# Rotary products of the second attention: full-height matmuls of two heads against 64-row matmuls of one head

## The diff under test

A product of `rope` takes one head: 64 rows of `rot` as weights and 77 columns of `krbd`, partitions 0 to 63 for `a = 0` and 64 to 127 for `a = 1`. The two halves write to two PSUM banks, `2c` and `2c + 1`. For that the columns of `wr` are laid out anew on loading, in four transfers where there was one, so that the lower half of a projected pair is a head of the first bank and the upper half one of the second. There are 32 products in a tile where there were 16. As a group now writes to both banks of its pair, `rope(0)` stands behind `project(2)`, just before `rope(1)`, and `rope(2)` stands behind `transpose_tile`, just before `rope(3)`.

```diff
-CW = 17
+CW = 20
@@
-            sp.dma_start(wr[:].rearrange("c q r -> c (q r)"), io["L1_xattn_w_q_rope"]).then_inc(c_w, 16)
+            for c in range(2):
+                for a in range(2):
+                    h0 = RD * (HC * c + HC // 2 * a)
+                    sp.dma_start(wr[:, NP2 // 2 * c:NP2 // 2 * (c + 1), RD * a:RD * a + RD],
+                                 io["L1_xattn_w_q_rope"][:, h0:h0 + HC // 2 * RD].rearrange("c (s r) -> c s r", r=RD)).then_inc(c_w, 16)
@@ def rope(g):
                     for q in range(2):
+                        at_k = LK * (2 * (g % 2) + q)
                         for w in range(2):
-                            last = nc.tensor.matmul(ps[:, g, 2 * LK * q:2 * LK * (q + 1)], rot[:, g, w, q, :],
-                                                    krbd[:, w, v].rearrange("p a k -> p (a k)"),
-                                                    start=False, stop=q == 1 and w == 1, skip_group_check=True)
+                            for a in range(2):
+                                r = slice(RD * a, RD * a + RD)
+                                last = nc.tensor.matmul(ps[:, g // 2 * 2 + a, at_k:at_k + LK], rot[r, g, w, q, :], krbd[r, w, v, a, :],
+                                                        start=False, stop=w == 1, skip_group_check=True)
@@ def body(i, u):
                     nope(0)
                     project(1)
                     nope(1)
+                    project(2)
                     rope(0)
-                    project(2)
                     rope(1)
                     nope(2)
@@
                     project(3)
                     nope(3)
-                    rope(2)
                 if live(i, u + 2):
                     transpose_tile(i, u + 2)
                 if live(i, u + 1):
+                    rope(2)
                     rope(3)
```

## The computation

```python
kv_c = kv @ w_kv_comp
qc = q @ w_q_down                                   # 96 wide
q_nope = (qc @ w_q_up).reshape(b, lq, H, HD)
q_rope = _rope((qc @ w_q_rope).reshape(b, lq, H, R), jnp.arange(lq)[None, :, None])   # R = 64
k_nope = (kv_c @ w_k_up).reshape(b, lk, H, HD)
k_rope = _rope(kv_c @ w_k_rope, jnp.arange(lk)[None, :])      # one for all heads
scores = (jnp.einsum('bqhd,bkhd->bhqk', q_nope, k_nope) + jnp.einsum('bqhr,bkr->bhqk', q_rope, k_rope)) * scale
attn = softmax(where(good, scores, neg))
out = (einsum('bhqk,bkhd->bqhd', attn, v).reshape(b, lq, H * HD)) @ w_out
```

## Where the time went without the edit

| | |
|---|---|
| time, median of 3 runs | 732.24 us (729.36 to 737.4) |
| the profiled execution: time, span | 730.02 us, 728.2 us |
| PE busy (share of the span) | 666.1 us (91%) |
| PE weight loads (PEld) | 580.7 us (80%) |
| VectorE (DVE) | 490.8 us (67%) |
| ScalarE (ACT) | 249.5 us (34%) |
| GpSimd (POOL) | 208.0 us (29%) |
| mean granted TensorE clock | 0.946 of full speed |

### One profiled run, no edit

One profiled execution on the slowest core, in us unless ns is written; L12 is line 12 of the kernel. 1 busy time (PEld: TensorE's weight loads), 2 busy tenths in 40 slices (PEclk: granted clock), 3 DMA queues, 4 the chain that ended last, 5 costly groups with the idle time before them and its releaser, 6 DMA issues.

```text
span 728.2 us, 13401 instructions
## 1 busy us (share of the span) xinstructions
PE 666.1 (91%) x4404; PEld 580.7 (80%) x4405; DVE 490.8 (67%) x1271; ACT 249.5 (34%) x713; POOL 208.0 (29%) x241
## 2 busy tenths in 40 slices
PE   7599999887987999999987899999999997999996
PEld 7498888754976777777766799999999996777775
DVE  5867677456642554554559788777887775788785
ACT  1256565424343323233341233333233332323322
POOL 0610110060004322322105444545445444212211
PEclk9599999859799999999997999999999998999999
DMA  8960000022112101101130000000000000000000
GB/s 260 320 177 2 1 2 2 1 65 72 51 65 95 43 29 36 43 22 43 22 116 2 1 2 1 1 1 1 2 2 1 1 1 1 14 23 15 23 23 22
DMA packets 24442, 29.23 MB, mean 40 GB/s; under 512 B 4836, under 2 KB 22278, under 8 KB 23878
## 3 DMA queue, kind: packets, MB, share of 16 engines
q1 hardware_dynamic: 20405, 21.34, 9.4%
q0 software_dynamic: 1872, 5.11, 2.5%
q10 hardware_dynamic: 2112, 2.10, 0.9%
HBM read 24.35 MB, written 4.19 MB: 39 GB/s over the span
## 4 chain that ended last, share of the span: by engine, by line
PE 75%; DVE 11%; issue 5%; ACT 4%; DMA 2%; POOL 2%; SPq 0%; DVEq 0%; POOLq 0%; ACTq 0%
PE ps L1525 15%; PE ps L1690 9%; PE ps L1616 8%; PE ps L1594 8%; PE ps L1344 5%; PE ps L1518 4%; PE ps L1603 3%; PE ps L1609 3%; PE ps L1375 3%; PE ps L1317 2%; PE ps L1334 2%; ACT part L756 1%; PE ps L1584 1%; DMA x<-in_x 1%; PE ps L1481 1%
## 5 line engine op out<-in xcount | busy, mean ns | idle before, releaser
L1525 PE MATMUL ps<-w,work 128*128 x468 | 122.0, 388 | 6.8 <-ACT work L654 6.5
L1011 DVE TENSOR_TENSOR work<-ps,b 128x256 f32<-128x256 f32 x117 | 49.6, 424 | 75.1 <-PE ps L1525 75.1
L1525 PEld LDWEIGHTS ps<-w,work 128*128 128x128 f32 x468 | 81.2, 192 | 18.7 <-issue 9.8
L466 POOL DMA_INDIRECT lg_all<-xn_dram,tok_i x39 | 37.1, 951 | 152.9 <-PE ps L1518 87.6
L654 ACT ACTIVATE work<-ps 128x256 f32<-128x256 f32 x117 | 44.8, 383 | 101.1 <-PE ps L1518 101.1
L1616 PE MATMUL ps<-krbd,rot 128*128 128x154 f32 x512 | 78.1, 296 | 1.5 <-DVE rot L1104 1.5
L1616 PEld LDWEIGHTS ps<-krbd,rot 128*128 128x128 f32 x512 | 70.9, 191 | 2.2 <-DVE rot L1104 2.2
L494 POOL TENSOR_TENSOR pc<-pc,pmax 128x616 f32<-128x616 f32 x32 | 39.0, 1217 | 56.0 <-DVE pmax L1116 56.0
L490 POOL TENSOR_TENSOR pc<-pc,psm 128x616 f32<-128x616 f32 x32 | 39.7, 1241 | 43.4 <-DVE psm L1124 43.4
L1206 DVE SCALAR_TENSOR_TENSOR acc<-ps,gates,acc 128x256 f32<-128x256 f32 x96 | 46.1, 480 | 3.5 <-PE ps L1690 1.5
L1594 PE MATMUL ps<-vw_hi,pcT_hi 128*128 128x256 f32 (+1 forms) x160 | 47.9, 299 | 0.0
(11 more groups left out here) (250 smaller groups left out, 1532.6 us busy)
## 6 DMA issues: line engine op xcount, KB each, us to landing
w<-in_L_ffn_w SPq DMA_DIRECT2D x6, 1024.0 KB
b<-in_L_ffn_b SPq DMA_DIRECT2D x3, 1024.0 KB, 4.4
x<-in_x ACTq DMA_DIRECT2D x4, 512.0 KB, 9.0
xn_dram<-payload SPq DMA_DIRECT2D x16, 128.0 KB, 1.7
we<-in_L_ffn_We SPq DMA_DIRECT2D x2, 1024.0 KB, 6.6
out<-y SPq DMA_DIRECT2D x16, 128.0 KB, 1.7
trig<-in_c_trig SPq DMA_DIRECT2D x1, 1024.0 KB, 10.9
b<-in_L_xattn_w_out SPq DMA_DIRECT2D x1, 1024.0 KB, 12.5
```

The lines of the kernel that those rows point to most:

```text
L1011: nc.vector.tensor_tensor(h0[:, s], ps[:, s, D:2 * D], b0[:, l, bass.ds(e, 1), :].squeeze(1), ALU.add).then_inc(sB["l_sb"], 1)
L1525: last = nc.tensor.matmul(ps[:, s, D:2 * D], hT[:, s, m, :], w0[:, bass.ds(e, 1), l, m, :].squeeze(1), start=m == 0, stop=m == DK - 1)
```

## Measured

Slower: a run takes 0.8% more time than it did.

| | before | after |
|---|---|---|
| time, median of 17 runs each | 730.47 us (727.46 to 737.55) | 736.2 us (733.87 to 741.75) |
| ratio, 95% interval | | 1.008 (1.0052 to 1.0107) |
| profiled execution: time, span | 730.02 us, 728.2 us | 735.49 us, 733.7 us |
| mean granted TensorE clock of it | 0.946 | 0.934 |

The account below looks back on a forecast made before the run. TensorE alone was taken to set the pace of the second attention; 10.9 us saved on rotary records less 8.3 us for changes of the array's shape left a gain of about 3 us: 727 us, range 717 to 738.

Parts of the forecast that it names:

- the sum: Second attention, 16 tiles: 10.9 us saved on rotary records less 8.3 us for shape changes, a gain of about 3 us.
- the two halves of the array run side by side: Rotary products, 64 records a tile: halves overlap, so 32 x 0.11 = 3.52 us a tile, 0.68 us less than before.
- The price of a change of the array's shape: Around rotary blocks: 0.13 us extra per change, four changes a tile, 0.52 us a tile, 8.3 us in all.
- the exit assumed alike: Leaving a rotary block costs what entering does, 0.13 us; cheaper exits would bring a gain of up to 7 us.
- the steady part alone decides: Second attention: what the rotary blocks gain or lose per tile, over 16 tiles, is gained or lost at the end.
- VectorE has slack: Second attention: VectorE has slack and TensorE alone sets the pace; no size given.
- the finer load of the weights lies ahead of its use: Loading of the weights in finer transfers: it lies far ahead of its use; no size given.

## Afterwards

### Why the prediction was wrong

The main cause: at the start of the attention the kernel with 64-row products leaves TensorE at half clock for longer, and in the steady tiles these products save less than the changes of the array's shape cost. The first makes the start 3.80 us longer in the traces, with a mean granted clock of 0.63 for 0.92; against two other kernels that have full-height products in the first tiles (26.22 and 26.45 us, 0.78) it is 2.2 to 2.4 us. The second makes a tile 0.09 us longer (13.07 us for 12.98), 1.4 us over 16 tiles. With full-height products in the first two tiles alone, the excess over the kernel before fell from 5.7 us to 2.1 us. That the measured 736.2 us still lies in the stated 717 to 738 us is owed to the width of the range: the sum has the wrong sign.

- That the two halves of the array run side by side was forecast at 0.11 us for a pair of records, and held. The 32 weight loads of a block start within 1.67 us, 0.054 us apart, so 64 records cost 3.45 us a tile where 3.52 us were forecast. This is the profile's timeline of weight loads of the kernel after:

```profile
488.44 1.86 PEld L1623 LDWEIGHTS ps<-krbd,rot 64*128 64x128 f32 x32
490.38 0.19 PEld L1613 LDWEIGHTS ps<-an_hi,qc_hi 96*128 96x128 f32 x1
```

  (1.86 - 0.19) / 31 = 0.054 us, and the first full-height load behind the block starts 490.38 - (488.44 + 1.67) = 0.27 us after the last 64-row one.
- The price of a change of the array's shape was taken as 0.13 us, from one entry in the first attention, with the exit assumed alike. This step failed in size: in the kernel after, the chain shows 4.27 - 3.45 = 0.82 us a tile for four changes, about 0.20 us each, and with four blocks in a tile in place of two the tile grew by 0.66 us, 0.164 us a change. At 0.13 us the sum was a gain of 0.16 us a tile; at 0.20 us the 0.75 us saved (4.20 - 3.45) become a loss of 0.07 us, and the tiles measure a loss of 0.09 us. At 0.164 us a tile would still gain 0.09 us, so the two readings of the price differ by as much as is at stake, and the measured tile agrees with the chain. Over 16 tiles that turns 2.6 us gained into 1.4 us lost, about 4 us of the 8.7 us between the sum's gain of 3 us and the measured loss of 5.7 us. The Trainium skill ("TensorEngine Tiling (Array Packing)", Tiling Modes, Key Properties) says that changing the tiling mode drains the engine; the traces agree in that a change costs time, 0.16 to 0.20 us.
- That the steady part alone decides was the step that failed outright. The clock was not in the sum at all. The kernel before enters the attention at 0.50 and is at 1.00 from 393 us; the kernel after stayed at 0.50 until about 408 us, while its records kept TensorE busy in 27.51 of 28.62 us. The kernel with 64-row products in four blocks of a tile instead of two repeats it (29.55 us, 0.64). With full-height products put back in the first two tiles, the start took 26.45 us at 0.78, and the kernel before with only the new order of the products 26.22 us at 0.78 and was no slower (ratio 0.9997), so it is not the order. In the traces of both the clock fell once more in the first tile and was back 7 us later.

  When extra products had brought the clock up beforehand, the kernels before and after took the same 11.19 us for the first tile's products; then the clock fell in the one with 64-row products, stayed at 0.50 for 24 us, and the next stretch took 19.01 us for 13.74. Which property of the 64-row products matters, their height, their 77 columns or the changes of shape beside them, was not tested apart. A slow clock does not need them: with all rotary products of a tile moved into one late block, TensorE ran 96-row products alone at the start, was busy in 6.80 of 6.80 us and stayed at 0.50.

  The Trainium skill ("TensorE: Matmul & The Clock Gate", Part 1) has the gate follow how busy the engine has been; the trace agrees where full-height products run, with the kernel before at 1.00 from 393 us, 0.8 us after its first rotary products, and differs at the start with 64-row blocks, with 18.00 busy us of 18.00 and a clock of 0.50; the measurement decides. In the steady tiles 64-row blocks ran at 1.00 throughout, so they do not bring a full clock down there.
- That VectorE has slack and the finer load of the weights lies ahead of its use held: the 13 steady tiles are TensorE's from end to end (169.86 busy us of 169.86).

What stays open: of the 1.75 us behind the 13 tiles, about 0.3 us goes with the steady cost of the last tiles, and most of the rest with a clock of 0.50 in a part of the last product of weights and values, 4.76 us for 3.56. The idle time ahead of it is the same in both (3.66 us). The clock also fell there in the kernel before with only the new order (5.09 us), so 64-row products are not needed for it; in the two traces with the old order and full-height products it did not (3.56 us). What decides it stays open.

### What to carry to other kernels

Splitting a matmul into half-height products pays only by what its weights or columns leave, so set that gain per block (here 1.05 us for 0.86 us of records in a group) against two changes of the array's shape, some 0.16 to 0.20 us each, and ask whether a block is long enough. Then look at what runs where TensorE starts at half clock: a form that is as fast at full clock can stay at the slower level for longer, so read the granted clock of the start apart from the steady tiles. A move that joins blocks must leave the engine that reads them its early start: one block in place of two cost 8%, as the mask came late, TensorE waited 2.27 us in a tile, and its clock fell to 0.90 on average.

### What the runs showed of the hardware that was not expected

A TensorE that is busy in every record is not thereby at the full clock. In a kernel with 64-row blocks it ran 18.00 us without a gap at 0.50 (1.2 GHz), and with 96-row products alone 6.80 us; where full-height rotary products stood in the first two tiles, it was at 1.00 (2.4 GHz) sooner, with the start at 0.78 on average for 0.63. In the kernel before, the clock fell from 1.00 to 0.50 at about 379 us, in the midst of products 8 rows high that kept the engine busy in 4.79 of 5.10 us, 2 us behind an idle gap of 0.91 us:

```profile
377.20:382.30 5.10, 4.79 (x29) 4.50 (x29) 4.28 (x13) 5.10 (x4) 0.54 (x2) 0.71 0.41 131
```
